# A mixture-of-experts layer on split matmuls: element-wise work moved between VectorE, ScalarE and GpSimd, the last product one slot later, the batch loop unrolled

**Profile.** How to read it: one execution, slowest core, us unless ns; L and a number is a source line. 1 busy time by engine, 2 the same in 40 slices (tenths; PEclk the granted TensorE clock), 3 DMA queues, 4 the chain that set the end, 5 groups by cost and what they waited for, 6 DMA issues and landing times.

```text
span 3073.8 us, 52091 instructions
## 1 busy us (share of the span) xinstructions
PE 2869.3 (93%) x17110; PEld 2515.8 (82%) x17110; DVE 2499.5 (81%) x3689; ACT 2171.4 (71%) x3198; POOL 994.0 (32%) x1141
## 2 busy tenths in 40 slices
PE   7999999998899999999999999999999999999998
PEld 7998999997788788888787878878887887888887
DVE  7999999995888788878787877888887787878886
ACT  6888988895666666666666666666666666666665
POOL 5888888884311111111111111211111121111110
PEclk9999999998999999999999999999999999999999
DMA  4444444442444444444444444444444444444443
GB/s 151 148 157 152 156 153 149 155 150 87 143 149 149 146 143 156 141 148 142 147 140 139 148 137 152 136 148 140 152 140 138 149 152 149 142 146 142 148 144 118
DMA packets 159906, 444.37 MB, mean 145 GB/s; under 512 B 16016, under 2 KB 73784, under 8 KB 159808
## 3 DMA queue, kind: packets, MB, share of 16 engines
q1 hardware_dynamic: 159808, 442.96, 44.7%
HBM read 401.97 MB, written 40.93 MB: 144 GB/s over the span
## 4 chain that ended last, share of the span: by engine, by line
PE 49%; DVE 13%; ACT 8%; issue 7%; ACTq 0%; DMA 0%; DVEq 0%
PE z_ps L52 11%; PE z_ps L54 11%; PE z_ps L53 11%; PE m_ps L1058 5%; PE m_ps L1060 5%; PE m_ps L1059 5%; DVE h_sums L1325 4%; ACT h L1186 3%; DVE h_sums L1328 3%; DVE h_sums L1331 2%; DVE h_sums L1334 2%; ACT h_sums L1186 2%; PE turn_ps L1040 1%; ACT h_hi L1221 1%; PE turn_ps L1032 1%
## 5 line engine op out<-in xcount | busy, mean ns | idle before, releaser
L1340 DVE TENSOR_TENSOR h_lo<-h_sums,h_hi 128x768 fp32r<-128x768 f32 (+1 forms) x512 | 570.6, 1115 | 67.5 <-ACT h_hi L1205 64.1
L1058 PE MATMUL m_ps<-h_hi,wo_ops 128*128 128x256 f32 x1792 | 523.4, 292 | 10.8 <-ACT node_table L1180 5.9
L1059 PE MATMUL m_ps<-h_lo,wo_ops 128*128 128x256 f32 x1792 | 509.3, 284 | 0.0
L1060 PE MATMUL m_ps<-h_hi,wo_ops 128*128 128x256 f32 x1792 | 508.4, 284 | 0.0
L1203 ACT ACTIVATE h_hi<-h_sums 128x768 fp32r<-128x768 f32 x256 | 217.0, 848 | 393.9 <-DVE h_sums L1325 389.1
L1315 DVE TENSOR_TENSOR h_lo<-h,h_hi 128x1024 fp32r<-128x1024 f32 x256 | 326.2, 1274 | 206.2 <-ACT h_hi L1221 202.4
L52 PE MATMUL z_ps<-h_hi,w_hi 128*128 128x512 f32 x1024 | 418.8, 409 | 74.0 <-ACT h L1186 70.0
L1205 ACT ACTIVATE h_hi<-h_sums 128x1024 fp32r<-128x1024 f32 x256 | 271.7, 1061 | 291.5 <-DVE h_sums L1334 291.5
L54 PE MATMUL z_ps<-h_hi,w_lo 128*128 128x512 f32 x1024 | 414.4, 405 | 23.2 <-issue 23.2
L990 POOL TENSOR_TENSOR products<-products 128x256 f32<-128x256 f32 x62 | 45.8, 739 | 1145.8 <-ACT products L1252 1145.8
L53 PE MATMUL z_ps<-h_lo,w_hi 128*128 128x512 f32 x1024 | 412.5, 403 | 0.0
(11 more groups left out here) (141 smaller groups left out, 6357.8 us busy)
## 6 DMA issues: line engine op xcount, KB each, us to landing
wo_ops<-wo_scratch SPq DMA_DIRECT2D x248, 896.0 KB, 6.3
adj_sb<-in_adj SPq DMA_DIRECT2D x128, 512.0 KB, 3.4
gate_row<-w_scratch SPq DMA_DIRECT2D x256, 256.0 KB, 4.4
x_sb<-in_x SPq DMA_DIRECT2D x64, 256.0 KB, 2.8
x_scratch<-x_sb SPq DMA_DIRECT2D x128, 128.0 KB, 1.8
ffn_x<-x_scratch SPq DMA_DIRECT2D x32, 512.0 KB, 5.9
out<-ffn_res SPq DMA_DIRECT2D x31, 512.0 KB, 3.6
wo_scratch<-wo_ops SPq DMA_DIRECT2D x8, 896.0 KB, 4.3
```

The source lines that it names most:

```text
L1058: pe.matmul(m_at(q), w_hi, x_hi[:, x, :], start=begins, stop=False, skip_group_check=True)
L1059: pe.matmul(m_at(q), w_hi, x_lo[:, x, :], start=False, stop=False, skip_group_check=True)
L1060: done = pe.matmul(m_at(q), w_lo, x_hi[:, x, :], start=False, stop=e == E - 1, skip_group_check=True)
L1340: dve.tensor_tensor(h2_lo[i][:, part, :], h2[:, part.start + 1:part.stop + 1, :], bits(h2_hi[i][:, part, :]), ALU.subtract).then_inc(S["h2 ...
```

**Starting point.**

| what | value |
|---|---|
| profiled execution, its own time | 3075.92 us |
| its span in the trace | 3073.8 us |
| TensorE (PE) busy | 2869.3 us, 93% |
| VectorE (DVE) busy | 2499.5 us, 81% |
| ScalarE (ACT) busy | 2171.4 us, 71% |
| GpSimd (POOL) busy | 994.0 us, 32% |
| expert stage, 2000 to 2900 us | PE 847.37, DVE 722.37, ACT 602.38, POOL 156.46 us of 900 |
| last batch, written out, 2900 to 3040 us | PE 133.84, DVE 109.20 us of 140 |
| PE waiting for "issue" in 2925 to 3040 us | no such row above the listing's end |
| stage from about 750 us to the end | the experts; before it attention |

**Reference program.**

```python
x = x + gnn(layernorm(x), adj, W, a)
r = layernorm(x)
w = softmax(mean(r, axis=0) @ Wr + br)          # [1024, 8], one gate per row
h = relu(bn1(einsum('bfd,edh->bfeh', r, W1) + b1))
h = relu(bn2(einsum('bfeh,ehk->bfek', h, W2) + b2))
y = einsum('bfeh,ehd->bfed', h, Wo) + bo
out = x + einsum('bfed,fe->bfd', y, w)
```

**Change tried.** The output layer of step u is done in slot u and not in slot u-1, so its sums are made one slot before they are used. ReLUs of layer 2 write a tile of their own (`h2`), the gated rows and sums lie in `g2`; ScalarE does these ReLUs ahead of the rounding of layer 1. Rounding and rests of the seven operands are one instruction each instead of two. The sums of the products (four instructions, two of them on pairs) and the residual, added in place, are on VectorE, which also copies three of the seven products; the normalisation is on ScalarE, with a shift made by GpSimd in three small operations. Four buffers hold x1 and the output. All batches are written out.

```diff
-    Z1, Z2, Y = 4, 2, 1
+    Z1, Z2 = 4, 2
+    XB = 4
...
-        res = [sb(f"ffn_res{i}", [P, CT, D]) for i in range(2)]
+        x1_sb = [x1_first] + [sb(f"ffn_x1{i}", [P, CT, D]) for i in range(1, XB)]
-        h2 = sb("h2_sums", [P, 8, HALF])
+        h2 = sb("h2", [P, KB, BANK])
+        g2 = sb("h2_sums", [P, 8, HALF])
...
# GpSimd: residual() and combine() are gone, and this is new
+            def shift_rows(n):
+                pool.tensor_tensor(half_shift[:, :], norm.mv[:, :, 0], minus_half[:, :], ALU.mult)
...
+                pool.tensor_tensor(half_shift[:, :], half_shift[:, :], norm.rstd[:, :], ALU.mult)
...
+                pool.tensor_tensor(shift[:, :], half_shift[:, :], half_shift[:, :], ALU.add)
...
# TensorE, one slot: layer 2 of u+2, transposes, output layer of u, layer 1 of u+4
+                for d in range(KB):
+                    t = tile_due(u, 1 + d, 1)
+                    if t is not None and u >= 0:
+                        pe.wait_ge(norm.xn_ready, t + 1)
...
+                        transpose_x(turn, d)
+                for h in range(2):
+                    t = tile_due(u, 3 + h, -1)
...
+                        transpose_y(turn, h)
+                s = u
+                if is_step(s):
+                    pe.wait_ge(S["h2_lo_ready"], s + 1)
...
# ScalarE
+            def normalise(t):
+                act.wait_ge(S["shift_ready"], t)
+                wait(act, S["xT_psum"], 2 * t)
+                for s in range(CT):
+                    last = act.activation(norm.xn[:, s, :], x1_sb[t % XB][:, s, :], ACT.Identity,
+                                          bias=shift[:, s:s + 1], scale=norm.rstd[:, s:s + 1])
...
+            def slot(u):
+                first_relu(u + Z1 - 1, 1)
+                s = u + Z2
+                if is_step(s):
+                    wait(act, S["gated_ready"], s)
+                    for m in range(KB):
+                        act.wait_ge(S["z2_ready"], 2 * s + (m + 1))
+                        bn_relu(h2[:, m, :], z_ps[:, z2_bank[m], :], 1, s % E, m)
+                s = u + Z1 - 1
+                if is_step(s):
...
+                    act.activation(h1_hi[s % 2][:, :, :], h1[:, :, :], ACT.Copy)
+                first_relu(u + Z1, 0)
...
+                second_upper(u + Z2)          # h2_hi, one instruction of 128x1792
+                t = tile_due(u, 0, 1)
+                if t is not None and u >= 0:
+                    normalise(t)
...
# VectorE
+            def residual(t, half):
...
+                dve.tensor_tensor(rows, rows, w_bo[:, at:at + CT // 2, :], ALU.add)
+            def combine(t, part):
...
+                    put(prod[:, P6:P6 + 2, :], spread(prod[:, P1, :]), prod[:, P6:P6 + 2, :])
+                    put(comb[:, U3:U3 + 2, :], spread(prod[:, P6, :]), prod[:, P7:P7 + 2, :])
...
+                    put(comb[:, C22:C22 + 2, :], spread(comb[:, U3, :]), prod[:, P5:P5 + 2, :])
+                    put(comb[:, C12, :], comb[:, U4, :], prod[:, P3, :])
...
# every engine
-            with pe.Fori(1, B - 1) as b:
-                for u in range(US):
-                    slot(b, u, False)
...
+            for u in range(1 - Z1, NS):
+                slot(u)
```

More of the change, by code:

```diff
@@ L802, in ffn_block @@
     CT, CH = BANK // P, TB * P // BANK
-    US = CH * E
+    TILES = B * CH
+    NS = TILES * E
     HALF = BANK // 2
-    Z1, Z2, Y = 4, 2, 1
-    assert B >= 3 and KB == 2 and CT == 4
+    Z1, Z2 = 4, 2
+    XB = 4
+    assert B >= 3 and KB == 2 and CT == 4 and CH == 2
     B12, B11, B22, B21, T1, T3, T2, T4 = range(8)
     A21, A11, A22, A12, S1, S3, S2, S4 = range(8)
-    P1, P6, P7, P5, P2, P3, P4 = range(7)
+    P1, P6, P2, P7, P5, P4, P3 = range(7)
+    U3, U4, C22, C21, C12 = range(5)
     PRODUCTS = ((P1, A11, B11), (P2, A12, B21), (P5, S1, T1), (P7, S3, T3), (P6, S2, T2), (P3, S4, B22), (P4, A22, T4))
+    OPENERS = (P1, P2, P5, P3)
     ctx = ExitStack()
@@ L851, in m_at @@
             return m_ps[:, q // 2, (q % 2) * HALF:(q % 2 + 1) * HALF]
-        x1_in = [x1_first_in, sem("ffn_x1_in1")]
-        stored = [sem(f"ffn_stored{i}") for i in range(2)]
+        x1_in = [x1_first_in] + [sem(f"ffn_x1_in{i}") for i in range(1, XB)]
+        stored = [sem(f"ffn_stored{i}") for i in range(XB)]
         sums_in = [sem(f"wo_sums_in{i}") for i in range(2)]
@@ L864, in ffn_block, with is_step, tile_due @@
         S = {n: sem(f"ffn_{n}") for n in names}
[L865 to L886, removed]
+        COMBINES = 4
+        def is_step(s):
+            return 0 <= s < NS
+        def tile_due(u, at, ahead):
+            t = u // E + ahead
+            return t if u % E == at and 0 <= t < TILES else None
         block = ctx.enter_context(nc.Block())
@@ L896, in load_sums, with load_gate, load_x1, rows_out @@
                         .then_inc(sums_in[e % 2], DMA)
[L898 to L904, removed]
+            def load_gate(s):
+                sp.dma_start(gate[s % 2][:, :], w_dram[s % E, (s // E) % CH].partition_broadcast(P)) \
+                    .then_inc(gate_in[s % 2], DMA)
+            def load_x1(t):
+                sp.dma_start(x1_sb[t % XB][:, :, :], x1_dram[t % CH, t // CH]).then_inc(x1_in[t % XB], DMA)
+            def rows_out(t):
+                return out[t // CH].rearrange("(c s p) d -> c p s d", c=CH, p=P)[t % CH]
+            def slot(u):
+                e = u + 1
+                if 0 <= e < E:
                     sp.wait_ge(S["wo_lo_ready"], e + 1)
@@ L909, in slot @@
                         load_sums(e + 2)
[L910 to L932, removed]
+                s = u + 1
+                if E <= s < NS:
+                    sp.wait_ge(S["step_done"], s - 1)
+                    if s < E + 2:
+                        sp.wait_ge(ops_stored[s % 2], DMA * (E // 2))
+                    sp.dma_start(bits(wo_ops[s % 2][:, :, :, :]), wo_dram[s % E]).then_inc(ops_in[s % 2], DMA)
@@ new lines, in slot @@
+                t = tile_due(u, 6, -1)
+                if t is not None:
+                    sp.wait_ge(S["out_ready"], 2 * (t + 1))
+                    sp.dma_start(rows_out(t), x1_sb[t % XB][:, :, :]).then_inc(stored[t % XB], DMA)
+                t = tile_due(u, 0, 2)
+                if t is not None:
+                    wait(sp, stored[t % XB], DMA * (t // XB))
+                    load_x1(t)
+                s = u + Z2 + 2
+                if u >= -Z2 and s < NS:
+                    sp.wait_ge(S["gated_ready"], s - 1)
+                    load_gate(s)
@@ L939, in _ @@
             sp.wait_ge(w_stored, DMA)
[L940 to L943, removed]
-            for u in range(US):
-                slot(0, u, False)
-            with sp.Fori(1, B - 1) as b:
-                for u in range(US):
-                    slot(b, u, False)
-            for u in range(US):
-                slot(B - 1, u, True)
-            for h in (1, 0):
-                rows = slice(h * CT // 2, (h + 1) * CT // 2)
[L953 to L957, removed]
+            for s in range(2):
+                load_gate(s)
+            for u in range(-Z1, NS):
+                slot(u)
+            t = TILES - 1
+            for i, h in enumerate((1, 0)):
+                rows = slice(h * CT // 2, (h + 1) * CT // 2)
+                sp.wait_ge(S["out_ready"], 2 * t + (i + 1))
+                sp.dma_start(rows_out(t)[:, rows, :], x1_sb[t % XB][:, rows, :]).then_inc(stored[t % XB], DMA)
+            for i in range(XB):
+                sp.wait_ge(stored[i], DMA * (TILES // XB + (1 if i == t % XB else 0)))
             for i in range(2):
@@ L974, in weight_sums @@
                 pool.wait_ge(sums_in[e % 2], DMA * KB * (e // 2 + 1))
-                for i, (dst, left, right, op) in enumerate(((S1, A21, A22, ALU.add), (S3, A21, A11, ALU.subtract),
-                                                            (S2, S1, A11, ALU.subtract), (S4, A12, S2, ALU.subtract))):
+                for dst, left, right, op in ((S1, A21, A22, ALU.add), (S3, A21, A11, ALU.subtract),
+                                             (S2, S1, A11, ALU.subtract), (S4, A12, S2, ALU.subtract)):
                     if dst == S2:
@@ L1003, in slot @@
[L1003 to L1013, removed]
@@ L1015, in _ @@
-            for e in range(3):
-                weight_sums(e)
[L1017 to L1021, removed]
-                for u in range(US):
-                    slot(b, u, False)
-            for u in range(US):
-                slot(B - 1, u, True)
+            def shift_rows(n):
+                pool.tensor_tensor(half_shift[:, :], norm.mv[:, :, 0], minus_half[:, :], ALU.mult) \
+                    .then_inc(S["half_shift_ready"], 1)
+                pool.wait_ge(norm.rstd_ready, n)
+                pool.wait_ge(S["half_shift_ready"], n - 1)
+                pool.tensor_tensor(half_shift[:, :], half_shift[:, :], norm.rstd[:, :], ALU.mult) \
+                    .then_inc(S["mean_rstd_ready"], 1)
+                pool.wait_ge(S["mean_rstd_ready"], n - 1)
```

(250 more changed lines are left out.)

218 lines of the change are left out of this document (71 added, 147 removed).

**Predicted.** The prediction took TensorE, with gaps, to bound the expert stage: of 175 us recoverable, 60 us were left for remaining stalls and the clock, so 115 us gained, giving 2965 us, range 2925 to 3035 us.

**After the run.** Change in run time: -4.9%.

The kernel after takes 2927.44 us (median of 4 runs, 2926.21 to 2929.89) against 3078.11 us before (now also 4 runs): a ratio of 0.9511, 95% interval 0.9492 to 0.953. That is 151 us less; 2965 us was predicted, with a range of 2925 to 3035 us, so the time lies at its lower edge.

The account below looks back on a forecast made before the run.

Parts of the forecast that it names:

- TensorE bounds the stage and no matmul is saved; at most some 175 us can come back.: Expert stage: TensorE is the bound; its idle time and clock of 0.98 cost some 175 us over 256 steps.
- The estimate of 8.4 us for a step without stalls: Expert stage: matmuls at full clock with sixteen transposes per tile, estimated at 8.4 us a step against 9.1 us before.
- GpSimd slows VectorE, and its removal takes the stalls away.: Around tile ends: GpSimd sums stretch a VectorE subtraction from 0.43 to 0.85 us; TensorE then waits 2.10 us for a ReLU.
- ReLUs first and a slot of slack (sums made one slot before they are used) take stalls away too.: Element-wise chain around tile ends: the new order and slack help close TensorE's gaps; no separate size given.
- VectorE stays below TensorE, near 7.3 of 8.5 us a step.: Expert stage: VectorE gains about 7 us of work per tile, loses other work and slowing, and stays below TensorE.
- A stall of 1 to 2 us per tile remains at the normalisation.: ScalarE, right before the slot whose transposes want it: normalisation stalls 1 to 2 us per tile and delays next ReLUs.
- 60 of the 175 us are left for these stalls and the clock.: Expert stage: 60 us of the 175 us stay lost to the normalisation's effects and the clock, leaving 115 us gained.
- The clock, counted at 0.2 us a step of the loss: TensorE in the expert stage: a clock of 0.98 makes 0.2 of the 0.7 us lost per step.
- Written-out code as the way to end slower.: Unrolled batches: instruction waits of 4.6 us a tile cost about 150 us, giving about 3115 us; slower had chance 0.07.

**Why the prediction was right in its direction and cause, and too low in its gain.**

**The main cause.** In the kernel before, GpSimd's additions (the sums of the products and the residual) held up VectorE's subtractions, in the worst slot 2.78 us instead of 0.69. ScalarE stood in order behind VectorE, and TensorE stood behind ScalarE in every tile. Shown from both sides: with GpSimd's additions cut to 4 of every 256 columns in the kernel before, TensorE's waits for the ReLU fell from 61.4 to 0.5 us and the time by 78 us to 3002.9 us; with the additions put back on GpSimd in the kernel after, the time rose from 2927.4 to 3034.1 us, 107 of the 151 us. The second cause is that the loop is written out: alone that saved 34 us, and with GpSimd's additions cut as well 62 to 78 us. The shares of the two depend on which goes first, as each covered part of the other.

**TensorE bounds the stage and no matmul is saved; at most some 175 us can come back.** Right, with a ceiling that was a little low. The pace went from 9.09 to 8.49 us a step (one expert on 512 rows), which is 154 us over 256 steps. The estimate of 8.4 us for a step without stalls was a little high: with the last repeated wait removed, by the normalisation put ahead of the rounding on ScalarE, the stage ran 6760 matmuls in 1200 us, 143.8 steps of 8.34 us, and the kernel took 2893.2 us, 185 us less than before (176 by the ratio).

**GpSimd slows VectorE, and its removal takes the stalls away.** Right for the stalls behind ScalarE and VectorE, by the two runs named above. But the prediction gave all the gaps to this chain. Of some 121 us that TensorE waited from 800 to 2900 us in the kernel before, 27 us were "issue" waits, which went when the loop was written out; with GpSimd's additions cut and the loop kept they were 55 us. The ceiling of 175 us was read from the pace of TensorE, so it held whoever made the gaps.

**ReLUs first and a slot of slack (sums made one slot before they are used) take stalls away too.** Not as the change stands, and not as a gain of their own. With GpSimd's additions back, the kernel after lost 107 us through one chain: stretched sums, late rounding, and behind it the normalisation on ScalarE. But with the normalisation put ahead of the rounding as well, it took 2933.0 us with all additions on GpSimd, 114 us less than the kernel before written out (105 by the two ratios), which also has them there. So the new order can take up most of the disturbance; which part of it does so was not tried apart. Once the disturbance is gone it adds nothing that shows: the old order, with GpSimd's additions cut and the batches written out, took 2925.1 us, as fast as the kernel after. That run leaves additions out; the old order with the additions on VectorE was not tried.

**VectorE stays below TensorE, near 7.3 of 8.5 us a step.** Right side, a little smaller: 980.51 us in 141.4 steps is 6.9 us. The work that VectorE takes on is 4.8 us a tile (sums 2.5, residual 1.4, copy of three products 0.95) and not 7.

**A stall of 1 to 2 us per tile remains at the normalisation.** The place was right, the size at the lower end: 31 waits of 31.0 us in all, 1.0 us each. With the normalisation put ahead of the rounding on ScalarE these waits went and the time fell by 34 us to 2893.2 us. That the normalisation also delays the next ReLUs shows in no repeated wait of TensorE: two waits for a ReLU, 1.4 us in all, from 800 to 2900 us.

**60 of the 175 us are left for these stalls and the clock.** This is the term that was mis-sized. About 24 us were left (175 - 151), or 34 us by the run without the waits. The clock, counted at 0.2 us a step of the loss, came back whole, 0.98 to 1.00: a wait of 0.9 us before one tile's transposes is followed by a granted clock of 1.00, while one of 3.1 us, with the additions back on GpSimd, is followed by 3.2 us at the lower of the two levels, 1.2 instead of 2.4 GHz (starts 0.21 us apart instead of 0.12).

**Written-out code as the way to end slower.** The sign was wrong. The prediction took five "issue" waits of the kernel before as what written-out code might bring; they were the loop's, and the written-out code had no repeated one. The gain from it stood in no term of the sum: 34 us alone, 62 to 78 us once the GpSimd stalls were gone. That the time still fell inside the range, at 2927 us above a lower edge of 2925 us, is in part luck.

The Trainium skill, in "Runtime: NRT & Kernel Launch", section "Instruction fetch mechanics", says that a taken branch breaks the sequential prefetch and, where its target is not among the pages already held, stalls until that page is fetched. The trace agrees as to the place: with small GpSimd work and the loop kept, TensorE waited 55.4 us in 24 issue waits, two at each of twelve returns. That the fetch is what it waited for is not shown by a row.

**What to carry to other kernels.**

When an engine off the critical path reads SBUF beside VectorE, compare the longest and the usual duration of the same VectorE instruction; a stretch there is paid for by whatever stands in order behind it. Before writing off a cost as small (a loop's branch, a wait), ask which larger stall covers it: removing the larger one brings it out, and two removals can be worth more than their sum (here 145 us together, 112 us alone). Put the once-a-tile piece that another engine needs next ahead of the piece with slack: here a swap of two pieces on ScalarE was worth 34 us, and 101 us where the chain before it was late; with it, most of a disturbance that was still there no longer reached TensorE.

**What was not expected of the hardware.**

A loop over two tiles (one batch) cost TensorE two waits at each of twelve returns, 2.1 and 2.5 us in the mean with GpSimd's additions cut. They are waits that the profile puts on no other engine. Behind one pair the matmuls were 0.43 us apart instead of 0.23. And GpSimd's additions are stretched too, and not only VectorE's: a 128x256 addition takes 0.74 us in the first of the sums, but three take 4.56 us, 1.5 us each, while VectorE works beside them.
